# Splitting the softmax exponentials and the down-projection weight loads of a macaron block in two

**Profiler page.** One profiled execution on the slowest core, in us unless ns is written; L12 is line 12 of the kernel. 1 busy time (PEld: TensorE's weight loads), 2 busy tenths in 40 slices (PEclk: granted clock), 3 DMA queues, 4 the chain that ended last, 5 costly groups with the idle time before them and its releaser, 6 DMA issues.

```text
span 6804.7 us, 98596 instructions; the slowest of 8 cores (6766.1 to 6804.7 us)
## 1 busy us (share of the span) xinstructions
PE 5649.3 (83%) x27920; PEld 2695.9 (40%) x27920; DVE 1427.8 (21%) x2645; ACT 903.9 (13%) x1472; POOL 366.0 (5%) x695
## 2 busy tenths in 40 slices
PE   5888898988876776775776778687699999899999
PEld 2333333433332232433433443355344444344444
DVE  3111112100000124423443332322400000200000
ACT  0000000000000012211331432144100000000000
POOL 1111101000000110010010000000000000000000
PEclk8999999999988786787888888888799999899999
DMA  6677687555545442444434143412422244222233
GB/s 109 133 132 132 136 183 165 133 129 125 144 121 142 114 110 65 131 109 136 132 72 122 57 126 85 147 38 88 107 75 78 75 130 131 71 78 76 77 127 113
DMA packets 368745, 757.73 MB, mean 111 GB/s; under 512 B 42064, under 2 KB 111184, under 8 KB 362064
## 3 DMA queue, kind: packets, MB, share of 16 engines
q1 hardware_dynamic: 188496, 461.94, 22.1%
q0 software_dynamic: 99072, 136.36, 15.2%
q10 hardware_dynamic: 80640, 153.13, 6.2%
HBM read 734.49 MB, written 153.09 MB: 130 GB/s over the span
## 4 chain that ended last, share of the span: by engine, by line
PE 62%; DMA 24%; issue 5%; DVE 5%; ACT 2%; SPq 0%; POOL 0%; DVEq 0%; ACTq 0%; POOLq 0%
PE f_pp L537 15%; PE f_pp L482 13%; PE f_pp L491 13%; PE a_pA L763 3%; DMA a_wA<-wq_sc 3%; PE a_pB L789 3%; PE a_pPV L1051 3%; PE a_pL L1058 2%; DMA f_cvt<-wo_t 2%; DMA f_cvt<-wq_t 2%; DMA a_wB<-wo_sc 2%; DMA f_cvt<-wv_t 2%; DMA f_cvt<-wk_t 2%; PE a_pA L954 2%; PE a_pB L893 2%
## 5 line engine op out<-in xcount | busy, mean ns | idle before, releaser
L482 PE MATMUL f_pp<-f_rbf,f_wg 128*128 128x512 bf16 x5632 | 1293.9, 388 | 218.2 <-DVE f_wg L448 118.0
L537 PE MATMUL f_pp<-f_g,f_wd 128*128 128x512 bf16 x5632 | 1247.5, 385 | 141.9 <-DMA f_wd<-wd_sc 110.1
L491 PE MATMUL f_pp<-f_rbf,f_wu 128*128 128x512 bf16 x5632 | 1247.9, 380 | 0.0
L482 PEld LDWEIGHTS f_pp<-f_rbf,f_wg 128*128 128x128 bf16 x5632 | 548.2, 99 | 948.2 <-issue 325.3
L537 PEld LDWEIGHTS f_pp<-f_g,f_wd 128*128 128x128 bf16 x5632 | 556.0, 99 | 833.0 <-issue 190.2
L491 PEld LDWEIGHTS f_pp<-f_rbf,f_wu 128*128 128x128 bf16 x5632 | 552.3, 98 | 668.0 <-issue 6.3
L500 DVE SCALAR_TENSOR_TENSOR f_g<-f_pp,s_su,f_gt 128x1024 bf16<-128x1024 f32 x176 | 226.0, 1284 | 2354.8 <-PE f_pp L491 1736.8
L497 ACT ACTIVATE f_gt<-f_pp,s_sg 128x1024 f32<-128x1024 f32 x176 | 196.2, 1114 | 2401.8 <-PE f_pp L482 1160.6
L893 PE MATMUL a_pB<-a_ao,a_wB 128*128 128x256 bf16 x2048 | 274.5, 291 | 119.2 <-DMA a_wB<-wo_sc 117.4
L543 DVE SCALAR_TENSOR_TENSOR f_rc<-f_pp,s_sde,f_rc 128x1024 f32<-128x1024 f32 x64 | 82.2, 1284 | 1265.7 <-PE f_pp L537 986.5
L954 PE MATMUL a_pA<-a_xk,a_wA 128*128 128x256 bf16 x2048 | 256.2, 279 | 75.4 <-DMA a_wA<-wq_sc 73.4
(11 more groups left out here) (131 smaller groups left out, 2819.6 us busy)
## 6 DMA issues: line engine op xcount, KB each, us to landing
f_wg<-wg_sc SPq DMA_DIRECT2D x132, 512.0 KB, 3.4
f_wu<-wu_sc SPq DMA_DIRECT2D x132, 512.0 KB, 3.4
f_wd<-wd_sc SPq DMA_DIRECT2D x48, 1408.0 KB, 7.2
a_wA<-wq_sc SPq DMA_DIRECT2D x256, 256.0 KB, 3.5
a_wB<-wo_sc SPq DMA_DIRECT2D x256, 256.0 KB, 4.4
a_wA<-wk_sc SPq DMA_DIRECT2D x128, 256.0 KB, 2.9
a_wB<-wv_sc SPq DMA_DIRECT2D x128, 256.0 KB, 2.7
f_wg<-wg_t POOLq DMA_DIRECT2D x88, 256.0 KB, 5.6
```

What stands on the lines that cost most here:

```text
L482: e.matmul(ppg[:, o:o + w], gw[:, dc * 128:(dc + 1) * 128], F.rbf[dc][:, o:o + w], start=(dc == 0), stop=(dc == NDC - 1)),
L491: e.matmul(ppu[:, o:o + w], uw[:, dc * 128:(dc + 1) * 128], F.rbf[dc][:, o:o + w], start=(dc == 0), stop=(dc == NDC - 1)),
L537: e.matmul(ppd[:, o:o + w], dw[:, hc * 128:(hc + 1) * 128], F.g[hc][:, o:o + w], start=(hc == 0), stop=(hc == NHC - 1)),
```

**Old kernel.**

| what | value |
|---|---|
| time, median of 2 runs | 7312.49 us (7304.08 to 7320.9) |
| the profiled execution's own time | 6806.4 us |
| its span, slowest core (all cores) | 6804.7 us (6766.1 to 6804.7) |
| granted TensorE clock, core 0 | 0.908 |
| TensorE matmul busy | 5649.3 us (83%) |
| ScalarE busy | 903.9 us (13%) |
| TensorE idle before L537 on a `wd_sc` load | 110.1 us in 10 waits |
| `wd_sc` load, issue to landing, min/median/max | 2.2 / 6.6 / 16.9 us |

**Computes.**

```python
# x: (8, 2048, 2048); FFN hidden 5632; 16 heads of 128; q(W) = (W - 128) * scale per row
x = x + 0.5 * ffn(layernorm(x))
x = x + attn(layernorm(x))
x = x + 0.5 * ffn(layernorm(x))

def ffn(x):                     # weights stored as integers 0..255
    return (silu(x @ q(Wg).T) * (x @ q(Wu).T)) @ q(Wd).T

def attn(x):
    xn = rms_norm(x, rms_w)
    q, k = rope(xn @ wq + bq), rope(xn @ wk + bk)
    v = xn @ wv + bv
    probs = softmax(causal(q @ k.T / sqrt(128)))
    return (probs @ v) @ wo + bo + x
```

**Modification.** The load of a down-projection weight block is issued as two halves of 704 KB, each writing two of the four keys. The exponential of a batch is issued for each pair of key blocks (512 columns, one PSUM bank) instead of for up to four.

```diff
-                P.dma("qs", lambda e, doc=doc, b=dw: e.dma_start(
-                    b[:], c.wd_sc[doc * 128:(doc + 1) * 128, :]),
-                    reads=[f"wd:{doc}"],
-                    writes=[f"fwd{par}q{qx}" for qx in range(4)])
+                for hx in range(2):
+                    P.dma("qs", lambda e, doc=doc, b=dw, o=hx * 2 * qcols:
+                          e.dma_start(
+                        b[:, o:o + 2 * qcols],
+                        c.wd_sc[doc * 128:(doc + 1) * 128, o:o + 2 * qcols]),
+                        reads=[f"wd:{doc}"],
+                        writes=[f"fwd{par}q{2*hx}", f"fwd{par}q{2*hx+1}"])
...
-                P.add("act", lambda e, tb0=tb0, tbw=tbw, pten=pten, PT=PT,
-                      ub=ub: e.activation(
-                    PT[:, tb0 * QG:(tb0 + tbw) * QG], pten[:, 0:tbw * QG],
-                    AF.Exp, scale=INV_SQRT_HD, bias=ub[:, 0:1]),
-                    reads=pbanks(pname, 0, tbw * QG) + [ubik],
-                    writes=[f"{ptk}:{tb0 + i}" for i in range(tbw)])
+                for sb0 in range(0, tbw, 2):
+                    sw = min(2, tbw - sb0)
+                    P.add("act", lambda e, tb0=tb0, sb0=sb0, sw=sw, pten=pten,
+                          PT=PT, ub=ub: e.activation(
+                        PT[:, (tb0 + sb0) * QG:(tb0 + sb0 + sw) * QG],
+                        pten[:, sb0 * QG:(sb0 + sw) * QG],
+                        AF.Exp, scale=INV_SQRT_HD, bias=ub[:, 0:1]),
+                        reads=pbanks(pname, sb0 * QG, sw * QG) + [ubik],
+                        writes=[f"{ptk}:{tb0 + sb0 + i}" for i in range(sw)])
```

**Outcome.** The kernel now needs 1.1% less time.

The change made the kernel faster by about 1.1%: the ratio of its time to that of the kernel before is 0.9889, with a 95% interval of 0.9866 to 0.9912. The medians of all timed runs are 7043.0 us (11 runs) against 7262.84 us (10 runs); in many of them one half of the chip ran at a lower clock, and every ratio here leaves those out. The times that the ratio keeps are 6715.0 to 6731.9 us after and 6786.0 to 6810.1 us before, so it stands for some 75 us.

The account below looks back on a forecast made before the run. The prediction took attention's path to run through TensorE, whose score matmuls wait 68.0 us for exponentials. Savings of 25 us there and 4 us for the weight load, off 7312.5 us, gave 7284 us, range 7240 to 7332 us.

Parts of the forecast that it names:

- the sum: Whole kernel: 25 us from attention waits plus 4 us from the weight load, 29 us off 7312.5 us.
- the 4 us for the load: First FFN's second half: halved down-projection load lets a chunk start some 3 us sooner, gained about once; 4 us.
- The term for the waits: Attention: score matmuls get a bank about 0.4 us sooner; a good third of 68.0 us waits goes, 25 us.
- The cost to ScalarE: Attention: each split exponential costs ScalarE 0.26 us more, eating part of the lead by the third and fourth batch.
- The way to the other side: Attention: ScalarE paces scores in the four latest groups; waits up to 67 us longer, netting some 40 us: 7350 us.

**Why the prediction missed.**

**The main cause.** The kernel got faster because TensorE waits less for the exponentials in attention, and because its granted clock rises with that. The gain lies in the heads of groups 4 to 7, the groups of queries whose heads have a third batch of scores that must wait for the exponentials of the first. Of the 74.0 us that they gained on core 0, 35.0 us are idle time and 39.0 us are matmuls that run faster, with the clock at 0.92 to 0.95 in groups 4 to 6 where it was 0.78 to 0.83. In the mean of the eight cores it is 35 and 26 us. Splitting the exponentials alone gave a ratio of 0.9898 (0.9871 to 0.9926), nearly all of the 0.9889. Splitting them while both halves stayed tied to both banks gave 1.0035 (1.0021 to 1.005). Filling the wait with other matmuls, with whole exponentials, took the waits from 68.0 to 3.4 us, the heads of the four groups on core 0 from 504.2 to 378.1 us and the clock in them to 0.92 to 0.95.

**The place and the direction were right.** The forecast put the gain into the waits of the score matmuls on the exponentials, 68.0 us in the kernel before, and took a bank that comes free sooner for the mechanism.

**The step that failed: the sum had no term for the clock.** It counted what was taken off the waits, "an estimate of 25 us", and let every matmul keep its duration. The trace of the kernel before gave a hint that wasn't followed: a granted clock of 0.78 to 0.87 in the stretches with the waits, while the second FFN ran at 1.00 from 6200 to 6400 us. The runs showed that the clock brought 18 to 39 us of busy time by core, 26 us in the mean, beside 35 us of idle time: 39.0 us on core 0 and 21.9 us on core 7. The time of the kernel is that of its slowest core, and the slowest before was core 0, on which the clock had cost the most. This step decided the miss: with the waits' term at its true size and the 4 us for the load the sum would have been 40 us, inside the range.

**The term for the waits was too small.** "A good third of the 68.0 us" was expected, and 35.6 us went, more than half. The estimate counted a bank free about 0.4 us sooner. In group 4 the wait fell by 0.64 us, from 0.92 to 0.28 us: the first half takes 0.69 us where the whole took 1.11 us, and it also starts 0.21 us sooner after its scores begin (0.49 us, where the whole started at 0.70 us), since it needs one bank of scores and not two. The cost to ScalarE was priced too high, at 0.26 us for each exponential split, the sum of two durations less one. It was busy 17.5 us longer for 194 more instructions on core 0, about 0.09 us each. One reason is that an exponential starts before the last has ended: two whole ones of 1.11 us start 1.01 us apart.

**The halved weight load** was put at 4 us, since the conversion's chain sets the pace. With it alone the kernel stood at 0.998 (0.9957 to 1.0004), and TensorE's waits for the load fell from 110.1 to 103.4 us. In the other kernels with the whole load these waits were 102.2 to 107.0 us. That agrees with a small term, and with none.

**The way to the other side** that was named, ScalarE pacing the score phase, happens in the last group and doesn't make the kernel slower. There each bank of the third and fourth batch waits 0.20 to 0.28 us for its half, yet a head waits 0.88 us in all, against 1.33 us before. It limits the gain: that group went from 143.8 to 138.1 us. Its price of up to 67 us was also too high by its own terms: it split four exponentials in every head of four groups, where the heads of groups 4 to 7 have two, three, three and four to split.

**What to carry to other kernels.**

Where TensorE stops for about a microsecond in every period, look at the granted clock of that very stretch, on every core, before pricing the wait: here each microsecond of removed waiting brought back 0.5 (core 1) to 1.1 us (core 0) more in faster matmuls, about 0.75 us in the mean. Smaller exponentials shortened such a wait only where each was also tied to its own PSUM bank: tied to both banks they made it longer (81.8 us for 68.0 us). Putting other matmuls into the wait did better here than shortening it, as it left 3.4 us of waits and added nothing to ScalarE.

**What the runs showed of the hardware.**

In the kernel before, with waits of about 0.9 to 1.2 us in each head, the clock fell 23 to 33 times per core in the 64 heads of groups 4 to 7, so behind about every second wait, and in group 4 of core 0 it also stayed at full level through five waits of 0.92 us in a row. With the exponentials split it never fell behind the openings of groups 4 and 5, but 6 or 7 times in the last group, where a head has four waits of 0.20 to 0.28 us. With other matmuls put into the wait it never fell behind the openings at all. Whether it is the length of one wait or their sum that counts isn't separated by these runs.

The falls differ between cores of one execution, with the same waits. In group 6 of the kernel before the clock was 0.78 on core 0 (142.3 us) and 0.91 on core 7 (124.8 us). The kernel's time is that of the slowest core, so a stretch whose clock can fall either way costs its bad case. Groups 0 and 1 run at half clock in all their heads, before and after, though TensorE is busy for 61.52 of 64.40 us in group 1 before, core 0:

```profile
2828.30:2892.70 64.40, 61.52 (x240) 23.79 (x238) 35.43 (x47) 28.12 (x48) 0.00 (x0) 0.50 0.00 1
```

What holds it there wasn't tried.
